# Loading most constants of a small language-model tower after the embedding's gathers, on one Trainium2 core

## The chip, the cores and the metric

The kernel runs on 1 core of one Trainium2 chip. The metric is the device time of one execution in microseconds (us). A core has TensorE (PE, with its weight loads PEld), VectorE (DVE), ScalarE (ACT), GpSimd (POOL) and SyncE (SP); 16 DMA engines move data between HBM and the on-chip memory, from queues that SyncE and GpSimd fill.

## The reference

Two sequences of 1024 token ids go through an embedding and two layers of model width 192. Cut to what matters here:

```python
h = tok(x)                      # gather rows of 64 from a table of 32000, project to 192, divide by rms, times norm_w
h = h + attn0(layernorm(h))     # 12 heads of 16, softmax over 1024 keys
h = h + moe0(layernorm(h))      # 8 experts, top 1
h = h + mamba(layernorm(h))     # convolution over 4, a scan of 8 x 8 states, gate
h = h + block1(layernorm(h))    # attention, mlp, 4 experts, top 2
```

```python
def _L0_tok_ref(token_ids, basin_coords, proj_w, norm_w):
    basin = basin_coords[token_ids]
    emb = jnp.einsum('bsk,dk->bsd', basin, proj_w)
    rms = jnp.sqrt(jnp.mean(emb * emb, axis=-1, keepdims=True) + EPS)
    return emb / rms * norm_w
```

## The kernel before

The 2048 tokens are 16 blocks of 128, one token per partition, and four groups of four blocks. The hidden state H stays on chip through the whole kernel. The work is a list of phases that each engine goes through in its own order; between phases an engine drains its own pipeline and the engines find each other by semaphores, and some places in the list are meeting points for all five engines.

The embedding is the first phase. SyncE loads the 2048 indices (idx_in), then FIRST_LOADS (the identity, the projection and the bias rows, counted on `first_consts`), then LOADS, 24 constants for all later stages, counted on `consts`. All of them go into SyncE's one DMA queue in that order. VectorE clamps the indices. GpSimd then issues 16 indirect DMAs (line 314), one for each block: 128 rows of 64 numbers, 256 bytes each, from the table in HBM; four of them make up a group's semaphore, `gathered0` to `gathered3`.

For each group TensorE waits for its four gathers and transposes the four blocks (line 324); the first transpose of all also waits for `first_consts`. ScalarE copies the result out of PSUM (line 338), and TensorE projects each block (line 329). VectorE copies each projected block into H (line 305), ScalarE sums its squares (line 341) and takes the root (line 342). VectorE finishes a group one group later: a reciprocal (line 294), the scaling by norm_w (line 296) and the layer norm's statistics (line 352).

At the phase's end VectorE and TensorE wait for all of LOADS:

```python
def consts_loaded(eng):
    eng.wait_ge(sem("consts"), 16 * len(LOADS))
```

The next phases are the first layer norm (lines 366 to 394), the projections of queries and keys (`qkv_*`, from line 413), in which SyncE loads the first heads' operands from one place on chip to another (`load_head`, line 495), and attention (`attn_*`, lines 511 to 747). After it comes the output projection (`wo_pe`, `wo_act`, `wo_dve`), the first that reads a constant of the later stages, wo0. Both layers' attentions use the same functions, with l = 0 and l = 1.

Sizes of the constants follow from their shapes in 4-byte numbers: ident 128 x 128, projT 64 x 192, rows 128 x 972, wqkv 128 x 2 x 384, wv 128 x 2 x 192, wo 96 x 2 x 192, w_in 128 x 2 x 392, w_x 128 x 3 x 72, ones 128 x 128; the index block is 128 x 16.

Of the kernel before, what the change touches and what calls it, by code (L numbers as in the profile page):

```python
# [19 lines left out]
NG = T // G  # L20
# [54 lines left out]
def build(nc, A, out):  # L75
    ctx = ExitStack()
    with ctx:
        def sb(name, shape, dt):
            return ctx.enter_context(nc.sbuf_tensor(name, shape, dt))
# [3 lines left out]
        def sem(name):  # L83
            if name not in sems:
                sems[name] = ctx.enter_context(nc.semaphore(name))
            return sems[name]
# [26 lines left out]
        wqkv = [sb(f"wqkv{l}", [P, DC, 2 * D], F32) for l in range(2)]  # L113
        wv = [sb(f"wv{l}", [P, DC, D], F32) for l in range(2)]
        wo = [sb(f"wo{l}", [DH, DC, D], F32) for l in range(2)]
        wr = [sb(f"wr{l}", [P, DC, E], F32) for l, E in enumerate((E0, E1))]
        upper = sb("upper", [P, P], F32)
        ones = sb("ones", [P, P], F32)
        smask = sb("smask", [P, 2, P], F32)
        iota = sb("iota", [P, P], F32)  # L120
# [3 lines left out]
        order = sb("order", [P, E0], F32)  # L124
        w_in = sb("w_in", [P, DC, DI + NS], F32)
        w_x = sb("w_x", [P, IC, 72], F32)
        b_x = sb("b_x", [72, 1], F32)
# [122 lines left out]
        def barrier(eng, k):  # L250
# [5 lines left out]

        FIRST_LOADS = [(ident[:, :], A["ident"]), (projT[:, :], A["projT"]), (rows[:, :], A["rows"])]
        LOADS = [(c96[:, :], A["c96"]), (c128[:, :], A["c128"]),
                 (wqkv[0][:, :, :], A["wqkv0"]), (wv[0][:, :, :], A["wv0"]), (wo[0][:, :, :], A["wo0"]),
                 (wqkv[1][:, :, :], A["wqkv1"]), (wv[1][:, :, :], A["wv1"]), (wo[1][:, :, :], A["wo1"]),  # L260
                 (wr[0][:, :, :], A["wr0"]), (wr[1][:, :, :], A["wr1"]), (tokc[:, :], A["tokc"]), (pcol[:, :], A["pcol"]), (spare[:, :], A["spare"]),
                 (order[:, :], A["order"]), (upper[:, :], A["upper"]), (ones[:, :], A["ones"]),
                 (smask[:, :, :], A["smask"]), (iota[:, :], A["iota"]), (w_in[:, :, :], A["w_in"]), (w_x[:, :, :], A["w_x"]), (b_x[:, :], A["b_x"]),
                 (b_z[:, :], A["b_z"]), (w_out[:, :], A["w_out"]), (ssum[:, :, :], A["ssum"])]


        def embed_sp(sp):
            sp.dma_start(idx_in[:, :], A["x"]).then_inc(sem("idx_loaded"), 16)
            for dst, src in FIRST_LOADS:
                sp.dma_start(dst, src).then_inc(sem("first_consts"), 16)  # L270
            for dst, src in LOADS:
                sp.dma_start(dst, src).then_inc(sem("consts"), 16)

        def first_loaded(eng):
            eng.wait_ge(sem("first_consts"), 16 * len(FIRST_LOADS))

        def consts_loaded(eng):
            eng.wait_ge(sem("consts"), 16 * len(LOADS))

        def embed_dve(v):  # L280
            v.memset(epsc[:, 0:1], 1e-5)
            v.memset(epsc[:, 1:2], 1e-8).then_inc(sem("eps_set"), 1)
            c = Chain(v, sem("embed_dve"))
            v.wait_ge(sem("idx_loaded"), 16)

            c(v.tensor_scalar(idx_w[:, :], idx_in[:, :], 0.0, float(VOCAB), ALU.is_lt, ALU.mult))
            c(v.tensor_tensor(idx_f[:, :], idx_in[:, :], idx_w[:, :], ALU.add))
            v.tensor_scalar(idx[:, :], idx_f[:, :], 0.0, float(VOCAB - 1), ALU.max, ALU.min).then_inc(sem("idx_ready"), 1)
            first_loaded(v)
            o = ROW["norm_w"]  # L290

            def finish(g):
                v.wait_ge(sem("rms_root"), g + 1)
                c(v.reciprocal(rr_e[:, 4 * g:4 * g + 4], rr_e[:, 4 * g:4 * g + 4]))
                for b in range(4 * g, 4 * g + 4):
                    v.scalar_tensor_tensor(H[:, b, :], H[:, b, :], rr_e[:, b:b + 1], rows[:, o:o + D], ALU.mult, ALU.mult)\
                     .then_inc(sem("H_embedded"), 1)
                for b in range(4 * g, 4 * g + 4):
                    v.wait_ge(sem("H_embedded"), b + 1)
                    stats(v, b)  # L300

            for g in range(NG):
                for b in range(4 * g, 4 * g + 4):
                    v.wait_ge(sem("emb_projected"), b + 1)
                    v.tensor_copy(H[:, b, :], PS[:, 4 + b % 4, 0:D]).then_inc(sem("emb_evac"), 1)
                if g:
                    finish(g - 1)
            finish(NG - 1)
            consts_loaded(v)
# [39 lines left out]
        def stats(v, b):  # L349

            if b >= 0:
                v.bn_stats(ST[:, b, :], H[:, b, :]).then_inc(sem("blocks_seen"), 1)
# [165 lines left out]
        def turn_cx(pe, j):  # L518
            g, k = j // DC, j % DC
            for q in range(4):  # L520
                b = 4 * g + q
                src = CX[:, b % 8, b // 8 * D + k * DH:b // 8 * D + (k + 1) * DH]
                last = pe.transpose(PS[0:DH, j, q * P:(q + 1) * P], src, ident[:, :])
            last.then_inc(sem("cx_turned"), 1)
# [79 lines left out]
        def copy_cx(act, l, j):  # L604
            g, k = j // DC, j % DC
            act.wait_ge(sem("cx_turned"), j + 1)
            dst = CXT[:, k, g // 2 * S:(g // 2 + 1) * S].rearrange("p (j c w) -> p c j w", j=4, c=8)[:, g % 2 * 4:g % 2 * 4 + 4]
            act.activation(dst, PS[0:DH, j, :].rearrange("p (c j w) -> p c j w", c=4, j=4), ACT.Identity,
                           bias=c96[:, C96[f"bv{l}"] + k:C96[f"bv{l}"] + k + 1]).then_inc(sem("cxT_ready"), 1)
# [138 lines left out]


        def wo_pe(pe, l):  # L750
            pe.wait_ge(sem("norm_done"), NH)
            for j in range(4, NG * DC):
                turn_cx(pe, j)
            for b in range(NB):
                pe.wait_ge(sem("cxT_ready"), 4 * (b // 8) + 2 * (b % 2) + 2)
                pe.wait_ge(sem("cxT_ready"), min(b % 8 + 1, 8))
                if b >= 8:
                    pe.wait_ge(sem("wo_added"), b - 7)
                for k in range(DC):
                    last = pe.matmul(PS[:, b % 8, 0:D], CXT[:, k, b * P:(b + 1) * P], wo[l][:, k, :], start=k == 0, stop=k == 1)  # L760
                last.then_inc(sem("wo_projected"), 1)

        def wo_act(act, l):
            for j in range(4, NG * DC):
                copy_cx(act, l, j)

        def wo_dve(v, l):
            v.wait_ge(sem("bo_added"), 1)
            for b in range(NB):
                v.wait_ge(sem("wo_projected"), b + 1)  # L770
                v.tensor_tensor(H[:, b, :], PS[:, b % 8, 0:D], H[:, b, :], ALU.add).then_inc(sem("wo_added"), 1)
                if b and l == 0:
                    v.wait_ge(sem("wo_added"), b)
                    stats(v, b - 1)
            if l == 0:
                v.wait_ge(sem("wo_added"), NB)
                stats(v, NB - 1)
# [322 lines left out]
        def mlp_sp(sp, W):  # L1100
            w1, w2, bb1 = W
            sp.dma_start(W1s[:, 0, :], w1[0]).then_inc(sem("mlp_w0"), 16)
            sp.dma_start(W2s[:, 0, :, :].rearrange("p k n -> p (k n)"), w2[0]).then_inc(sem("mlp_w0"), 16)
            sp.dma_start(B1s[:, 0, :], bb1[0]).then_inc(sem("mlp_w0"), 16)
# [268 lines left out]
        def attention(l, n=0, gain=None, bias=None):  # L1373
            return [
                ln(n, gain, bias),
                dict(pe=lambda e: qkv_pe(e, l, n), act=lambda e: qkv_act(e, l), dve=lambda e: qkv_dve(e, l),
                     pool=lambda e: qkv_pool(e, l), sp=lambda e: qkv_sp(e, l)),
                dict(pe=lambda e: attn_pe(e, l), act=lambda e: attn_act(e, l), dve=lambda e: attn_dve(e, l),
                     pool=lambda e: attn_pool(e, l), sp=lambda e: attn_sp(e, l)),
                dict(pe=lambda e: wo_pe(e, l), act=lambda e: wo_act(e, l), dve=lambda e: wo_dve(e, l)),  # L1380
            ]

        PHASES = [
            dict(sp=embed_sp, dve=embed_dve, pool=embed_pool, pe=embed_pe, act=embed_act),
            *attention(0),
            *clear(1), ln(1), router(0, 1),
# [8 lines left out]
                 sp=lambda e: mlp_sp(e, [A[f"mlp_{k}"] for k in ("w1", "w2", "b1")])),  # L1395
# [125 lines left out]
```

## Time and profile before

| what | us |
|---|---|
| median of three runs | 1365.4 (1361.73 to 1366.31) |
| the profiled execution | 1364.35 |
| its span, first to last instruction | 1362.5 |

The profile is of one execution, and its times count from the span's start. Over the span TensorE is busy for 85%, VectorE for 53%, ScalarE for 50% and GpSimd for 20%. The embedding ends, and the first layer norm begins, at about 44 us; the first output projection begins at 376.85 us. The mean granted TensorE clock is 0.921 of full speed over the span, and 1.00 throughout the embedding. SyncE's DMA queue is called q1 hardware_dynamic, GpSimd's q0 software_dynamic, and the queues that bring instructions are q8 and q14.

### The profile page before, as it was taken

To read this page: it belongs to the slowest core of one execution; us is meant where nothing else is said; L and a number is where in the kernel's file an instruction comes from. 1 tells how busy PE (TensorE), PEld (TensorE's weight loads), DVE (VectorE), ACT (ScalarE), POOL (GpSimd) and SP (SyncE) were. 2 spreads that over 40 slices of the span, in tenths; PEclk is the share of its full clock that TensorE was granted. 3 is DMA by queue.
4 is the path that set the end of the run, shared out by engine and by line. 5 is a ranking of instruction groups with operands and counts; after the bars stand their busy time and mean duration, and the time that the engine had idled before them with its cause. 6 is when DMAs were issued, how large, how long until landed. Compare 5 with 4: busy or idle time off the path is not lost. (4 is left out here: it accounts for less than half of the span.)

```text
span 1362.5 us, 23025 instructions
## 1 busy us (share of the span) xinstructions
PE 1156.6 (85%) x7632; PEld 671.9 (49%) x7632; DVE 715.8 (53%) x1251; ACT 686.8 (50%) x1335; POOL 268.8 (20%) x460
## 2 busy tenths in 40 slices
PE   3789999999983999757448999999998985699992
PEld 2453333333382888621225333333336665488882
DVE  2688888888443000046467888888851135100003
ACT  2457777777830333236035777777784221333330
POOL 4223110011002344210012311111101000444431
PEclk9989999999975999978669999999999995799997
DMA  7032222222013466410213222222201011466665
GB/s 104 2 46 36 37 36 32 32 32 35 2 47 96 150 189 196 124 31 9 61 46 47 28 34 36 35 35 35 35 2 36 1 47 47 140 195 192 194 186 167
DMA packets 63253, 96.63 MB, mean 71 GB/s; under 512 B 21132, under 2 KB 41236, under 8 KB 62932
## 3 DMA queue, kind: packets, MB, share of 16 engines
q1 hardware_dynamic: 55972, 81.32, 26.4%
q0 software_dynamic: 7040, 13.90, 3.7%
q8 instruction: 35, 0.57, 0.2%
q10 hardware_dynamic: 176, 0.59, 0.1%
q14 instruction: 30, 0.25, 0.1%
HBM read 63.36 MB, written 13.24 MB: 56 GB/s over the span
## 5 line engine op out<-in xcount | busy, mean ns | idle before, releaser
L687 DVE TENSOR_REDUCE arena<-PS 128x1 f32<-128x1024 f32 x384 | 453.2, 1214 | 63.6 <-PE PS L533 63.4
L626 ACT ACTIVATE arena<-PS 128x512 f32<-128x512 f32 x768 | 420.5, 602 | 125.6 <-PE PS L546 117.5
L546 PE MATMUL PS<-arena 99*128 99x512 bf16 x768 | 261.2, 382 | 6.5 <-ACT arena L626 3.6
L533 PE MATMUL PS<-arena 96*128 96x512 bf16 x768 | 230.9, 382 | 10.4 <-DVE arena L447 8.0
L558 PE MATMUL PS<-arena 128*32 128x256 f32 x3072 | 206.2, 385 | 0.0
L1070 DVE TENSOR_TENSOR arena<-PS,arena 128x384 f32<-128x384 f32 x34 | 18.9, 557 | 303.0 <-PE PS L1011 303.0
L546 PEld LDWEIGHTS PS<-arena 99*128 99x128 bf16 x768 | 72.2, 96 | 169.2 <-ACT arena L626 93.2
L1011 PE MATMUL PS<-arena 128*128 128x192 f32 x816 | 141.7, 330 | 1.6 <-DVE arena L1070 1.6
L1011 PEld LDWEIGHTS PS<-arena 128*128 128x128 f32 x816 | 131.7, 190 | 12.8 <-issue 12.8
L558 PEld LDWEIGHTS PS<-arena 128*32 128x32 f32 x3072 | 80.4, 109 | 111.9 <-ACT arena L626 56.5
L1049 ACT ACTIVATE arena<-PS,arena 128x256 f32<-128x256 f32 x204 | 78.0, 481 | 85.1 <-PE PS L1001 85.1
L533 PEld LDWEIGHTS PS<-arena 96*128 96x128 bf16 x768 | 70.7, 98 | 84.8 <-DVE arena L687 20.5
L956 POOL DMA_INDIRECT arena<-xrows,arena x68 | 69.0, 1015 | 209.8 <-DVE arena L875 180.5
L648 POOL TENSOR_TENSOR arena<-arena,ones 128x8 bf16<-128x8 f32 x48 | 9.7, 202 | 459.7 <-DVE arena L687 459.6
L963 POOL DMA_INDIRECT yrows<-arena x68 | 67.2, 988 | 164.3 <-DVE arena L1070 153.9
L999 PE MATMUL PS<-arena 128*128 128x256 f32 x408 | 95.6, 385 | 0.0
L999 PEld LDWEIGHTS PS<-arena 128*128 128x128 f32 x408 | 76.5, 194 | 9.3
L394 PE MATMUL PS<-ident,arena 128*128 128x128 f32 x160 | 31.0, 380 | 58.1 <-DVE arena L371 58.1
L1039 ACT ACTIVATE arena<-PS,c 128x256 f32<-128x256 f32 x38 | 19.4, 562 | 82.6 <-PE PS L989 82.6
L394 PEld LDWEIGHTS PS<-ident,arena 128*128 128x128 f32 x160 | 28.5, 199 | 61.3 <-issue 32.9
L1001 PE MATMUL PS<-arena 64*128 64x256 f32 x408 | 53.2, 393 | 0.0
L989 PE MATMUL PS<-ident,arena 128*128 128x128 f32 x136 | 22.7, 293 | 26.6 <-DMA arena<-xrows,arena 25.2
(168 smaller groups left out, 1077.5 us busy)
## 6 DMA issues: line engine op xcount, KB each, us to landing
arena<-in_moe_w SPq DMA_DIRECT2D x68, 576.0 KB, 4.4
arena<-arena SPq DMA_DIRECT2D x96, 96.0 KB, 2.7
arena<-arena SPq DMA_DIRECT2D x96, 64.0 KB, 2.7
arena<-yrows SPq DMA_DIRECT2D x12, 384.0 KB, 5.6
arena<-in_moe_b SPq DMA_DIRECT2D x34, 96.0 KB
arena<-arena SPq DMA_DIRECT2D x96, 32.0 KB, 2.3
arena<-arena SPq DMA_DIRECT2D x192, 1.5 KB
xrows<-arena SPq DMA_DIRECT2D x2, 1536.0 KB, 6.6
```

What stands on the lines that cost most here:

```text
L394: last = pe.transpose(PS[:, j, q * P:(q + 1) * P], XT[:, b, both(k)], ident[:, :])
L533: last = pe.matmul(PS[:, SQ_BANK[x % 2] + half, :], KQ[1][s][0:KA, qb * P:(qb + 1) * P], KQ[0][s][0:KA, half * 512:(half + 1) * 512], star ...
L546: pe.matmul(PS[:, bank, :], KQ[0][s][:, kb * P:(kb + 1) * P], KQ[1][s][:, half * 512:(half + 1) * 512], start=True, stop=True).then_inc(se ...
L558: last = pe.matmul(PS[VW * j:VW * (j + 1), 7, 0:S // 4], VS[:, s, kb, :], PR[:, x % 8, j * (S // 4):(j + 1) * (S // 4)], start=kb == 0, st ...
L626: act.activation(PR[:, x % 8, half * 512:(half + 1) * 512], PS[:, sk_slot(x, half)[0], :], ACT.Exp, scale=HD ** -0.5).then_inc(sem("k_take ...
L687: v.tensor_reduce(MX[:, s, qb:qb + 1], PS[:, SQ_BANK[x % 2]:SQ_BANK[x % 2] + 2, :].rearrange("p a b -> p (a b)"), AX, ALU.max)\
L956: pool.indirect_dma_start(XIN[:, j % 2, r, :], None, XROWS[l], bass.IndirectOffsetOnAxis(ap=TOK[:, c:c + 1], axis=0))\
L963: pool.indirect_dma_start(YROWS[l], bass.IndirectOffsetOnAxis(ap=DEST[:, c:c + 1], axis=0), YB[:, j % 2, r, :], None)\
L999: pe.matmul(PS[:, 1 + f, 0:R], W1s[:, s, f * P:(f + 1) * P], XTT[:, s, f % 2, :], start=True, stop=False)
L1001: pe.matmul(PS[:, 1 + f, 0:R], w1_rest(s, f), rest(XTT[:, s, 1 - f % 2, :], f % 2), start=False, stop=True).then_inc(sem("mlp_up"), 1)
L1011: last = pe.matmul(PS[:, 7, r * D:(r + 1) * D], HT[:, s, f, r * P:(r + 1) * P], W2s[:, s, f, :], start=f == 0, stop=f == FC - 1)
L1049: act.activation(HT[:, s, f, 0:R], PS[:, 1 + f, 0:R], ACT.Gelu, bias=B1s[:, s, f:f + 1])\
```

## The change

LOADS is cut to what the first attention reads before its output projection: c96, c128, wqkv0, wv0 and ones (which moves up). The other 19 constants become LATE_LOADS, counted on a semaphore of their own, `late_consts`. SyncE issues them after it has seen all four groups of gathers arrive. TensorE, ScalarE and VectorE wait for all of them at the start of the output projection, in both layers.

```diff
         LOADS = [(c96[:, :], A["c96"]), (c128[:, :], A["c128"]),
-                 (wqkv[0][:, :, :], A["wqkv0"]), (wv[0][:, :, :], A["wv0"]), (wo[0][:, :, :], A["wo0"]),
-                 (wqkv[1][:, :, :], A["wqkv1"]), (wv[1][:, :, :], A["wv1"]), (wo[1][:, :, :], A["wo1"]),
+                 (wqkv[0][:, :, :], A["wqkv0"]), (wv[0][:, :, :], A["wv0"]), (ones[:, :], A["ones"])]
+        LATE_LOADS = [(wo[0][:, :, :], A["wo0"]), (wqkv[1][:, :, :], A["wqkv1"]), (wv[1][:, :, :], A["wv1"]), (wo[1][:, :, :], A["wo1"]),
                  (wr[0][:, :, :], A["wr0"]), (wr[1][:, :, :], A["wr1"]), (tokc[:, :], A["tokc"]), (pcol[:, :], A["pcol"]), (spare[:, :], A["spare"]),
-                 (order[:, :], A["order"]), (upper[:, :], A["upper"]), (ones[:, :], A["ones"]),
-                 (smask[:, :, :], A["smask"]), (iota[:, :], A["iota"]), (w_in[:, :, :], A["w_in"]), (w_x[:, :, :], A["w_x"]), (b_x[:, :], A["b_x"]),
+                 (order[:, :], A["order"]), (upper[:, :], A["upper"]), (smask[:, :, :], A["smask"]), (iota[:, :], A["iota"]), (w_in[:, :, :], A["w_in"]), (w_x[:, :, :], A["w_x"]), (b_x[:, :], A["b_x"]),
                  (b_z[:, :], A["b_z"]), (w_out[:, :], A["w_out"]), (ssum[:, :, :], A["ssum"])]
...
                 sp.dma_start(dst, src).then_inc(sem("first_consts"), 16)
             for dst, src in LOADS:
                 sp.dma_start(dst, src).then_inc(sem("consts"), 16)
+            for g in range(NG):
+                sp.wait_ge(sem(f"gathered{g}"), 64)
+            for dst, src in LATE_LOADS:
+                sp.dma_start(dst, src).then_inc(sem("late_consts"), 16)
...
+        def late_loaded(eng):
+            eng.wait_ge(sem("late_consts"), 16 * len(LATE_LOADS))
...
         def wo_pe(pe, l):
+            late_loaded(pe)
             pe.wait_ge(sem("norm_done"), NH)
...
         def wo_act(act, l):
+            late_loaded(act)
             for j in range(4, NG * DC):
...
         def wo_dve(v, l):
+            late_loaded(v)
             v.wait_ge(sem("bo_added"), 1)
```

## Rows read from the trace of the kernel before

**Rows 1.** Busy time by stretch: start:end length, busy us (instructions) per engine, clock, DMA, GB/s.

```profile
0.00:15.56 15.56, 0.00 (x0) 0.03 (x1) 0.61 (x5) 0.00 (x0) 9.77 (x14) 1.00 0.79 150
15.56:44.30 28.74, 15.84 (x48) 11.78 (x48) 15.77 (x52) 13.29 (x42) 5.70 (x7) 1.00 0.43 42
53.66:70.40 16.74, 16.71 (x48) 6.37 (x48) 7.16 (x11) 10.01 (x19) 7.58 (x10) 1.00 0.14 17
```

**Rows 2.** TensorE in order of time: start, us, instruction [idle before, releaser].

```profile
15.56 1.03 PE L324 MATMUL PS<-ident,arena 128*64 128x128 f32 x4 [15.56 <-DMA arena<-in_coords,arena]
...
23.62 1.06 PE L324 MATMUL PS<-ident,arena 128*64 128x128 f32 x4 [2.08 <-DMA arena<-in_coords,arena]
...
29.30 1.06 PE L324 MATMUL PS<-ident,arena 128*64 128x128 f32 x4 [1.02 <-DMA arena<-in_coords,arena]
...
33.90 1.06 PE L324 MATMUL PS<-ident,arena 128*64 128x128 f32 x4
```

**Rows 3.** TensorE's waits to 44 us: waiter, releaser, us in total, times, longest.

```profile
PE PS L324 <- DMA arena<-in_coords,arena: 18.7, 3, 15.6
```

**Rows 4.** VectorE in order of time, at the embedding's end.

```profile
43.11 1.13 DVE L352 BATCH_NORM_STATS2 arena<-H 128x6 f32<-128x192 f32 x4
...
44.82 1.03 DVE L366 BATCH_NORM_AGGREGATE arena<-arena 128x2 f32<-128x6 f32 x14 [0.24 <-issue]
```

**Rows 5.** GpSimd in order of time, first and last of its 16 gathers.

```profile
3.25 1.10 POOL L314 DMA_INDIRECT arena<-in_coords,arena  x1 [2.81 <-DVE arena L288]
...
22.14 0.94 POOL L314 DMA_INDIRECT arena<-in_coords,arena  x1 [0.30 <-issue]
```

**Rows 6.** The embedding's gathers, line 314: issue to landing.

```profile
DMA to landing us min/median/max: 6.3/7.4/12.1
```

**Rows 7.** The experts' gathers, line 956 (128 rows of 768 bytes): issue to landing.

```profile
DMA to landing us min/median/max: 2.5/3.6/8.6
```

**Rows 8.** DMA queues from 0 to 34 us: packets, MB, share of 16 engines.

```profile
q0 software_dynamic: 512, 0.53, 38.2%
q1 hardware_dynamic: 3556, 3.02, 33.8%
```

**Rows 9.** DMA queues from 5 to 10 us.

```profile
q1 hardware_dynamic: 696, 0.95, 76.5%
q0 software_dynamic: 58, 0.06, 15.4%
```

**Rows 10.** DMA queues from 0 to 5 us.

```profile
q1 hardware_dynamic: 486, 0.55, 39.6%
```

**Rows 11.** DMA queues from 25 to 27.5 us.

```profile
q0 software_dynamic: 57, 0.06, 76.9%
q1 hardware_dynamic: 94, 0.05, 10.1%
```

**Rows 12.** DMA throughput from 30 to 34 us, in 40 slices of 0.1 us.

```profile
GB/s 17 29 33 21 9 4 0 0 0 0 0 0 0 0 0 0 0 0 0 0 0 0 0 0 0 0 0 0 0 0 0 0 0 0 0 0 0 0 0 0
```

**Rows 13.** SyncE's DMA issues in order of time.

```profile
4.82 0.43 SPq L272 DMA_DIRECT2D wo<-in_wo  x1
...
24.98 0.36 SPq L272 DMA_DIRECT2D ssum<-in_ssum  x1
66.46 15.42 SPq L495 DMA_DIRECT2D arena<-arena  x24
```

**Rows 14.** TensorE in order of time, at the output projection.

```profile
376.85 3.42 PE L760 MATMUL PS<-wo,arena 96*128 96x192 f32 x20
```

**Rows 15.** DMA queues from 10 to 15 us.

```profile
q0 software_dynamic: 115, 0.13, 58.7%
q1 hardware_dynamic: 747, 0.60, 42.6%
```

**Rows 16.** DMA from 40 to 46 us: throughput in 40 slices, and its only queue.

```profile
GB/s 0 0 0 0 0 0 0 55 0 0 0 0 0 0 0 0 0 0 0 0 0 0 0 0 0 0 0 0 0 0 0 0 0 0 0 0 55 0 0 0
...
q14 instruction: 2, 0.02, 1.0%
```

## The prediction, made before the change was run

> **What bounds the kernel now.** I read the stage table first, then TensorE's, GpSimd's, SyncE's and VectorE's instructions in order of time, and last the DMA queues in short stretches. The kernel is a chain of stages, each of which needs all of the one before: the first layer norm needs the statistics of all 16 blocks of H, attention needs all of the norm. So a microsecond cut from the embedding is a microsecond cut from the end, unless a later stage waits for something that doesn't move with it.
>
> In its first 15.56 us TensorE does nothing while the DMA engines are 79% busy [rows 1]. Then it takes four groups of rows, whose transposes start at 15.56, 23.62, 29.30 and 33.90 [rows 2]. Before the first three it stands idle for gathered rows, 18.7 us in all [rows 3]; the fourth has no idle time before it, so its rows were there and TensorE was still busy with the third. VectorE closes the embedding with the last statistics, at 43.11 + 1.13 = 44.24 us [rows 4]. From the fourth group's start to there is 44.24 - 33.90 = 10.34 us.
>
> GpSimd is not late: it issues its 16 gathers at an even (22.14 - 3.25) / 15 = 1.26 us each [rows 5]. What is late is the rows: a gather here lands 7.4 us after its issue (median, at best 6.3) [rows 6], while the larger gathers of the experts' stage land after 3.6, at best 2.5 [rows 7]. Over the same time SyncE's queue moves 3.02 MB of constants [rows 8]. From 5 to 10 us that queue holds 76.5% of the engines' time and the gathers 15.4% [rows 9].
>
> **What the change does, part by part.**
>
> *Fewer loads ahead of the gathers.* The loads that stay are, from their shapes, x 8, ident 64, projT 48, rows 486, c96 and c128 20.5, wqkv0 384, wv0 192 and ones 64 KB: 1266.5 KB, or 1.30 MB. The queue had moved 0.55 MB by 5 us [rows 10] and 0.95 MB from 5 to 10 us [rows 9], 1.50 by 10 us. The 0.20 MB that it would no longer have take 0.20 / 0.95 x 5 = 1.05 us, so the early loads are through at about 9.0 us. Until then nothing changes: the gathers are behind there too. In that time they moved some 46 of their 512 packets (58 from 5 to 10 us, four fifths of it) [rows 8, 9].
>
> *When the fourth group lands.* After 9.0 us the gathers have the DMA engines alone. The early bound is that of the issue: the last gather is issued at 22.14 [rows 5], and with the experts' median of 3.6 us [rows 7] it lands at 25.7. The late bound is that of the gathers' own pace. From 25 to 27.5 us SyncE's queue is down to 10.1%, and still only 57 gather packets move, 22.8 per us [rows 11]; at that pace the 466 left after 9.0 need 20.4 us and end at 29.4. Between the two decides what a packet costs: 76.9% of 16 engines for 2.5 us over 57 packets is 0.54 us each [rows 11]. Engines kept busy would move 29.6 per us, more than the 32 / 1.26 = 25.4 that GpSimd issues, so on average they catch up with the backlog of the first 9 us, but slowly, and TensorE waits for the slowest engine's share of a group, which no row shows singly. I take the middle of the bounds, 27.5.
>
> The Trainium skill (DMA: Bandwidth & Descriptors, section Queues, rings and completion order) says that each DMA engine takes its queues in turn, one packet from each. By that, SyncE's queue costs a gather packet at most one of its own packets, 0.765 x 5 x 16 / 696 = 0.088 us from 5 to 10 us [rows 9]; an engine has 512 / 16 = 32 gather packets, so 2.8 us in all, of which the moved 57% of the bytes are 1.6. The last gather, which now lands by 30.6 (the DMA engines are idle from there) [rows 12], would come at 29.0 and the gain be 33.90 - 29.0 = 4.9 us. The long landing times of [rows 6] beside [rows 7] speak against so little; the 0.54 us in a stretch with little other traffic speaks for it.
>
> *What follows the fourth group.* Issues 4 x 1.26 = 5.0 us apart leave TensorE time for its 4.60 us per group (29.30 to 33.90) [rows 2]. VectorE's work from 15.56 to the end is 15.77 us for four groups, under 4.0 each [rows 1], so it doesn't fall behind either. The 10.34 us behind the fourth group stay. The embedding ends at 27.5 + 10.3 = 37.8: a gain of 33.90 - 27.5 = 6.4 us, with bounds of 33.90 - 29.4 = 4.5 and 33.90 - 25.7 = 8.2.
>
> *The 19 late loads.* SyncE now waits for the four groups and issues the rest from 27.5 on. Queued behind them on SyncE are the head loads of attention; they start at 66.46 [rows 13], so 60.1 after the change. Before, the same issues ran from 4.82 to 25.34, with one other of about half a microsecond (ones) among them: 20.0 us, with the stalls of a full queue in them [rows 13]. At the pace of an issue without a stall, half a microsecond with its gap (the first of them takes 0.43), they would take 9.5. So they end between 37.0 and 47.5, and with the 5.3 us by which the engines now outlast the last issue (25.34 to 30.6) [rows 12, 13] are in by 53, 7 us before the head loads. Their cover is the layer norm and the projection, in which DMA is idle (17 GB/s from 53.66 to 70.40 [rows 1]); without that slack, each microsecond over 60.1 would be a microsecond of attention. Cost: nothing.
>
> *The waits.* TensorE, ScalarE and VectorE wait for the late loads ahead of the output projection, whose first product starts at 376.85 [rows 14], over 300 us after they are in. The two layers have three such waits each, on engines side by side. Below: nothing. Above: the gap between two issues on GpSimd, 0.30 us [rows 5], twice, 0.6 us. I take nothing, since each is met when it comes. The shorter wait for the early constants, at the embedding's end, is met too: all of them are in by 30.6 today, and no engine shows it as its stop.
>
> *Sum.* The profiled execution took 1364.35 us (span 1362.5). 1364.35 - 6.4 = 1357.95, so **1358.0**. The median of the runs shown is 1365.4, 1.05 above that execution; from it the same gain gives 1359.0.
>
> **Rivals.**
>
> *A. The gathers set their own pace.* The constants cost them little beyond the first 9 us. For: 22.8 packets per us from 25 to 27.5, and 115 / 5 = 23.0 from 10 to 15 us, when SyncE's queue still had 42.6% [rows 11, 15]; the pace didn't rise as the other traffic fell. Against: landing at twice the time of the experts' larger gathers. Price: the late bound, 1364.35 - 4.5 = 1359.85; at its worst, when the last gather comes at 30.6 as today, 1364.35 - 3.3 = 1361.05. The Trainium skill's rule of turns, above, would be of this kind, with 1364.35 - 4.9 = 1359.45.
>
> *B. Full catch-up.* The last gather lands 3.6 us behind its issue: 1364.35 - 8.2 = 1356.15. For: 29.6 packets per us are possible. Against: the backlog at 9.0 us, 5 gathers issued (160 packets) and 46 moved, is 114 packets, and melts at only 4.2 per us.
>
> *C. The gain is lost behind SyncE.* The late loads hold the head loads up. It needs them to last past 60.1, that is 32 us for 1.72 MB; the 3.02 MB of before took about 30 beside the gathers. Price at that point: nothing; with 6.4 us more, all of the gain, 1364.35.
>
> *D. Slower: the late loads collide with instruction loading.* From 40 to 46 us the only DMA traffic is two packets of the instruction queue, at about 41.1 and 45.5 us [rows 16], and VectorE shows 0.24 us of idle time for nothing else at 44.82, in the aggregation ahead of the norm [rows 4]. Moved up by 6.4 they fall at 34.7 and 39.1, inside the late loads. If VectorE has to wait for such a packet, the nearest price is the longest landing of a gather in a crowded stretch, 12.1 us [rows 6]: 1364.35 - 6.4 + 12.1 = 1370.05. It makes the kernel slower from a delay of 6.4 us on, by over 0.3% from 10.5. Against: only 0.24 us of idle time stands beside them now, so they need not be what VectorE is about to execute.
>
> **How the numbers follow.** The forecast (fourth group between 26 and 29, a gain of 5 to 8 us) has 0.57; A 0.18; B 0.11; C and smaller losses together 0.08; D 0.06. A measurement of this kernel can tell about 0.3%, 4.1 us, from no change; so faster means under 1361.3. The forecast and B lie there, and A in most of its span (0.10 of 0.18): with little lost at the edges, faster 0.77. The rest of A and C are within 0.3%: 0.17. D is slower: 0.06. The range reaches down to B's 1356.15 less the 2.6 us by which the lowest run shown lies under the profiled execution, 1353.5, and up over A's worst and half of C's loss, 1363.0.
>
> **What would show it.** In the changed kernel's profile: transposes of the four groups near 12, 17, 22 and 27.5 us; the gathers' issues unchanged at 1.26 us; landing nearer 4 to 5 than 7.4; 10.3 us from the fourth group's start to the last statistics; SyncE's late issues between 27 and 48 with the head loads at about 60; everything behind shifted by the same 6.4. Wrong it would be if gather packets still took 0.5 us and moved at 23 per us from 10 to 25 us (A), if the first head load came later than 60 (C), or if VectorE stood idle for its own instructions between 34 and 45 (D).

## The result and the profile after

| | before | changed |
|---|---|---|
| median of 12 runs each, us | 1363.88 (1358.9 to 1366.7) | 1359.26 (1356.35 to 1362.29) |
| the profiled execution, us | 1364.35 | 1358.05 |
| its span, us | 1362.5 | 1356.2 |
| last statistics of the embedding end at, us | 44.24 | 39.35 |

The ratio is 0.997, with a 95% interval of 0.9956 to 0.9983: the kernel is 2.3 to 6.0 us faster, by the medians 4.6. In the profile the embedding ends 4.89 us earlier. The 12 runs of each kernel spread over 6 to 8 us, so below the effects are read from the embedding's end in each trace, and the runs' ratio stands beside it. Two traces can differ there by half a microsecond with nothing changed that would explain it (the first group below starts at 12.36 in one trace and at 12.98 in another), so smaller steps are not read as effects.

From the embedding's VectorE code on, the line numbers are 6 to 9 higher in the changed kernel: its transposes are line 330, its gathers 320. TensorE in order of time (start, us, instruction, idle time before it), to be held against [rows 2]:

```profile
12.36 1.03 PE L330 MATMUL PS<-ident,arena 128*64 128x128 f32 x4 [12.36 <-DMA arena<-in_coords,arena]
15.41 2.93 PE L335 MATMUL PS<-projT,arena 64*128 64x192 f32 x8 [2.02 <-ACT arena L344]
18.27 1.06 PE L330 MATMUL PS<-ident,arena 128*64 128x128 f32 x4
21.43 2.92 PE L335 MATMUL PS<-projT,arena 64*128 64x192 f32 x8 [2.10 <-ACT arena L344]
24.28 1.06 PE L330 MATMUL PS<-ident,arena 128*64 128x128 f32 x4
...
29.01 1.06 PE L330 MATMUL PS<-ident,arena 128*64 128x128 f32 x4
```

Before, three groups had idle time before them, put down to a DMA. Now only the first has. The other three have no idle time at all: TensorE still works on the group before. Inside the first two groups TensorE waits 2.02 and 2.10 us for ScalarE. In the kernel before these waits were 2.02 and 0.68 us, with a wait for rows after the first and ahead of the second. The second of ScalarE's table loads ran from 22.50 us, most of it while TensorE waited for the rows of the second group:

```profile
18.61 2.92 PE L329 MATMUL PS<-projT,arena 64*128 64x192 f32 x8 [2.02 <-ACT arena L338]
25.36 2.92 PE L329 MATMUL PS<-projT,arena 64*128 64x192 f32 x8 [0.68 <-ACT arena L338]
...
22.50 1.28 ACT L342 ACT_TABLE_LOAD   x1
```

ScalarE in the changed kernel, in order of time:

```profile
13.48 1.28 ACT L344 ACT_TABLE_LOAD   x1 [13.48 <-PE PS L330]
14.77 0.59 ACT L344 ACTIVATE arena<-PS 64x512 f32<-64x512 f32 x1
...
19.30 1.28 ACT L348 ACT_TABLE_LOAD   x1
20.59 0.30 ACT L348 ACTIVATE arena<-arena,epsc 128x4 f32<-128x4 f32 x1
20.80 0.57 ACT L344 ACTIVATE arena<-PS 64x512 f32<-64x512 f32 x1
```

ScalarE loads a function table for its first copy, and another for the first square root. The second group's copy (20.80) now stands behind the second load. So the groups are 5.91, 6.01 and 4.73 us apart.

The gathers themselves. Landing, to be held against [rows 6]:

```profile
DMA to landing us min/median/max: 4.9/5.2/5.7
```

The median understates what the groups gain, since a group starts when its last gather has landed. Read for each gather alone, the last ones of the four groups land 8.3, 11.4, 12.1 and 9.2 us after their issue before, and 5.0, 5.6, 5.7 and 4.9 now. The kernel before starts its second group at 23.62, when its last gather is in (12.15 + 11.4 = 23.55), and its third at 29.30 (17.15 + 12.1 = 29.25).

The DMA queues from 5 to 10 us [rows 9], from 10 to 15 [rows 15], and from 15 to 20 and 20 to 25 us:

```profile
q1 hardware_dynamic: 718, 0.73, 56.5%
q0 software_dynamic: 90, 0.10, 35.5%
...
q0 software_dynamic: 130, 0.14, 88.7%
...
q0 software_dynamic: 119, 0.12, 85.5%
...
q0 software_dynamic: 134, 0.14, 90.0%
```

SyncE's queue is silent from 10 us on. The gathers move 25.5 packets per us (383 in 15 us), which is GpSimd's pace, not the 22.8 of [rows 11]. But their packets still take 85% or more of the engines' time by this count, some 0.55 us for a packet. This is a mean over packets of two sizes: 64 of the 130 from 10 to 15 us hold under 512 bytes.

The rest of the prediction's places: SyncE's late loads and head loads [rows 13], and VectorE at the embedding's end [rows 4].

```profile
27.17 0.33 SPq L275 DMA_DIRECT2D wo<-in_wo  x1
...
35.33 0.36 SPq L275 DMA_DIRECT2D ssum<-in_ssum  x1
60.85 15.42 SPq L501 DMA_DIRECT2D arena<-arena  x24
```

```profile
38.22 1.13 DVE L358 BATCH_NORM_STATS2 arena<-H 128x6 f32<-128x192 f32 x4
...
39.93 1.04 DVE L372 BATCH_NORM_AGGREGATE arena<-arena 128x2 f32<-128x6 f32 x14 [0.24 <-issue]
```

SyncE's first late load, at 27.17, also dates the landing of the last gather (22.23 + 4.9 = 27.1), since SyncE waited for nothing else.

### The profile page after: what moved, and what is told of

Read it like the earlier page. It is cut to its first block and busy times, and to the rows that moved or that the text cites. A ratio compares the mean times of both kernels' runs of the same rounds, so it can differ in the third digit from the quotient of the medians.

```text
span 1356.2 us, 23031 instructions
## 1 busy us (share of the span) xinstructions
PE 1154.7 (85%) x7632; PEld 668.6 (49%) x7632; DVE 716.0 (53%) x1251; ACT 686.2 (51%) x1335; POOL 269.5 (20%) x460
## 5 line engine op out<-in xcount | busy, mean ns | idle before, releaser
L539 PE MATMUL PS<-arena 96*128 96x512 bf16 x768 | 230.9, 381 | 10.5 <-DVE arena L453 8.0
L998 PE MATMUL PS<-ident,arena 128*128 128x128 f32 x136 | 22.8, 294 | 26.9 <-DMA arena<-xrows,arena 25.7
```

The source lines that it names most:

```text
L539: last = pe.matmul(PS[:, SQ_BANK[x % 2] + half, :], KQ[1][s][0:KA, qb * P:(qb + 1) * P], KQ[0][s][0:KA, half * 512:(half + 1) * 512], star ...
```

## The experiments

Two questions were open after the trace. Is it the order of the traffic that gains, and not the split or the shorter wait? And why does the fourth group start at 29.01, though its rows were in by 27.17?

| kernel | last statistics end at, us | gathers land after, us | ratio to before, 95% interval |
|---|---|---|---|
| before | 44.24 | 7.4 | |
| changed | 39.35 | 5.2 | 0.9956 to 0.9983 |
| late loads not held back | 43.78 | 7.7 | 0.9976 to 1.0012 |
| before, table loaded early | 43.93 | 7.9 | 0.9980 to 1.0006 |
| changed, table loaded early | 38.02 | 5.3 | 0.9937 to 0.9978 |
| all constants late | 37.89 | 3.5 | 0.9950 to 0.9986 |
| all late, table loaded early | 36.18 | 3.6 | 0.9931 to 0.9966 |
| the same, norm_w alone of the rows early | 36.05 | 3.5 | 0.9940 to 0.9972 |
| changed, a pause after the fourth gather | 39.36 | 3.5 | one run |
| changed, one row gathered for all | 43.99 | 9.7 | one run |

Each ratio is to runs of the kernel before made beside it. A single run's time tells nothing here, so of the last two only the trace is read.

**The late loads not held back.**

```diff
-            for g in range(NG):
-                sp.wait_ge(sem(f"gathered{g}"), 64)
             for dst, src in LATE_LOADS:
```

> The changed kernel, but SyncE issues the late loads at once, without waiting for the gathers: the split into two semaphores and the later waits are kept, the order of the traffic is almost that of before. If the gain comes from traffic kept away from the gathers, the embedding's last statistics end at about 44 us as before (changed kernel: 39.35) and the time is that of before within 0.3%. If it comes from the shorter wait for constants at the embedding's end, the last statistics still end near 44 but the first layer norm would follow sooner, and the time would lie near the changed kernel's. A cost of the added waits would show as a time above that of before.

The last statistics end at 42.65 + 1.13 = 43.78 us, gathers land as late as before, and three groups wait for rows again (18.2 us in all), as in [rows 3].

```profile
DMA to landing us min/median/max: 6.3/7.7/11.5
...
42.65 1.13 DVE L356 BATCH_NORM_STATS2 arena<-H 128x6 f32<-128x192 f32 x4
```

The ratio is 0.9994. So the gain comes from the order of the traffic: of its 4.89 us the split without the hold gives 0.46, no more than two traces differ by. The split and its six added waits cost nothing that shows.

**The kernel before, with the table loaded early.**

```diff
             act.wait_ge(sem("eps_set"), 1)
+            c(act.activation(sq_e[:, 0:1], epsc[:, 0:1], ACT.Sqrt, bias=epsc[:, 1:2]))
```

> The kernel before, with one square root of a single column put ahead of ScalarE's first wait for a transposed group, so that the table of the root is loaded while ScalarE has nothing to do; the two table loads of 1.28 us in the groups' chain go. Theory: in the kernel before the groups wait for rows, so this gains nothing: transposes of the second and third group stay at about 23.6 and 29.3, last statistics at 44.2, time within 0.3% of before. Rival: the loads stand in the chain of every version, and 1.3 to 2.6 us go here too (last statistics at 41.7 to 43).

ScalarE loads one table at 0.73 us and none later in the embedding. The third group starts at 29.00 (before: 29.30) with 1.07 us of idle time for its rows, and the end moves by 0.31 us:

```profile
29.00 1.06 PE L324 MATMUL PS<-ident,arena 128*64 128x128 f32 x4 [1.07 <-DMA arena<-in_coords,arena]
```

The rival's 1.3 to 2.6 us don't come; the ratio is 0.9993. In the kernel before, the table loads were covered by the waits for rows.

**The changed kernel, with the table loaded early.** The same added line.

> The changed kernel with the same early table load. Theory: since the change the groups no longer wait for rows after the first, but for ScalarE and TensorE, and the two table loads make the first two groups 5.9 and 6.0 us long instead of 4.7. Without them the first group starts at 12.36 as in the changed kernel, the fourth starts at 27.1 (when SyncE saw its rows land) instead of 29.01, and the last statistics end at 37.4 instead of 39.35: 1.9 us, about 0.14%. Rival: the fourth group waits for its rows until 29.0 anyway, and nothing changes.

```profile
12.98 1.03 PE L330 MATMUL PS<-ident,arena 128*64 128x128 f32 x4 [12.98 <-DMA arena<-in_coords,arena]
...
18.26 1.06 PE L330 MATMUL PS<-ident,arena 128*64 128x128 f32 x4 [0.58 <-DMA arena<-in_coords,arena]
...
23.09 1.06 PE L330 MATMUL PS<-ident,arena 128*64 128x128 f32 x4 [0.16 <-DMA arena<-in_coords,arena]
...
27.68 1.06 PE L330 MATMUL PS<-ident,arena 128*64 128x128 f32 x4
```

The same line that gains nothing clear before gains 1.33 us here (39.35 to 38.02, where 37.4 was expected). From the first group to the fourth it takes 14.70 us instead of 16.65, the 1.9 expected, but the first group came 0.6 us later in this execution. The second and third wait for their rows again, and only for 0.58 and 0.16 us. So the two bounds lie close together: without the table loads the rows set the starts of these groups, with them ScalarE.

**All constants late.** LOADS, too, is issued only after the four waits.

```diff
-            for dst, src in LOADS:
-                sp.dma_start(dst, src).then_inc(sem("consts"), 16)
             for g in range(NG):
                 sp.wait_ge(sem(f"gathered{g}"), 64)
+            for dst, src in LOADS:
+                sp.dma_start(dst, src).then_inc(sem("consts"), 16)
             for dst, src in LATE_LOADS:
```

> The changed kernel with c96, c128, wqkv0, wv0 and ones held back behind the gathers too: only the index block, ident, projT and rows (606 KB) go ahead of them. Theory: the lag of the gathers is built up by what loads beside the first ones, so the first group starts earlier than 12.36, at about 10.5, and with 16.65 us from the first group's start to the fourth's (as in the changed kernel) the fourth starts at about 27.2, the last statistics end at 37.5. Rival: landing 5.2 us after the issue is the gathers' own time with no other traffic; then the first group stays at 12 or later and the last statistics at 39.

```profile
10.90 1.03 PE L330 MATMUL PS<-ident,arena 128*64 128x128 f32 x4 [10.90 <-DMA arena<-in_coords,arena]
...
27.56 1.06 PE L330 MATMUL PS<-ident,arena 128*64 128x128 f32 x4
```

```profile
DMA to landing us min/median/max: 3.1/3.5/3.7
```

Landing falls to 3.5 us and the first group starts 1.46 us earlier than in the changed kernel. The fourth comes 16.66 us after the first, as there (16.65): the table loads are still in the chain. The first group and the end both come 0.4 us behind what was expected (10.5 and 37.5). The constants that the change left in front cost the gathers 1.7 us of landing. From 10 to 15 us the gathers' share is less than half, at the same number of packets:

```profile
q0 software_dynamic: 128, 0.13, 38.4%
```

That is 0.24 us for a packet (0.384 x 5 x 16 / 128), against 0.55 in the changed kernel, where the traffic of others had also ended by then.

**A pause after the fourth gather** asks why a packet takes longer there.

```diff
             for blk in range(NB):
+                if blk == 4:
+                    pool.wait_ge(sem("gathered0"), 64)
```

> The changed kernel, with GpSimd waiting before its fifth gather until the first four have landed, so that nothing is queued when it goes on at about 12.5 us. It costs time (last statistics about 40 to 42) and is run for one number. Theory: the 5.2 us of landing in the changed kernel is a queue left by the loads of the first 9 us, which never melts because the gathers are issued almost as fast as they are moved; after the pause the later gathers land in 3.5 us, as with all constants late, and their queue's share from 15 to 25 us falls from 85 to 90% to about 40%. Rival: a gather in this kernel takes 5 us whatever stands before it, and the share stays over 80%.

GpSimd issues the fifth gather at 11.92 us, 3.4 us late. The queue from 15 to 20 us, landing over all gathers, and landing over the twelve behind the pause are:

```profile
q0 software_dynamic: 125, 0.13, 38.9%
...
DMA to landing us min/median/max: 3.1/3.5/5.0
...
DMA to landing us min/median/max: 3.1/3.5/3.5
```

These are the theory's numbers: the first four gathers land after 4.4 to 5.0 us, the twelve behind the pause after 3.1 to 3.5, issued at the same pace as before. So the 5.2 us and the 0.55 us per packet are not a gather's own time. They are a lag that came with the early loads, that stayed through all 16 gathers of the changed kernel, and that one pause took away. Why it doesn't melt by itself no run shows: at 0.24 us a packet 16 engines would move 67 per us by an estimate (16 / 0.24), and GpSimd issues 25.5.

The price was expected as an end of 40 to 42 us. It ends at 38.23 + 1.13 = 39.36, that of the changed kernel: the last gather is issued 3.4 us later but lands only 2.0 us later (25.64 + 3.5 = 29.1 against 27.1), and there its group had to wait for TensorE until 29.01 anyway. That the two ends agree to a hundredth is luck.

**One row gathered for all tokens.**

```diff
-            v.tensor_scalar(idx[:, :], idx_f[:, :], 0.0, float(VOCAB - 1), ALU.max, ALU.min)...
+            v.tensor_scalar(idx[:, :], idx_f[:, :], 0.0, 0.0, ALU.max, ALU.min)...
```

> The changed kernel with all indices clamped to row 0 of the table (this changes the result: every token gets the first row's embedding). If the scatter of the rows over HBM makes a gather packet last 0.55 us, landing falls well under 5.2 us and the queue's share from 10 to 25 us well under 85%. If the standing queue makes it, or one row asked for again and again is no faster, both stay within a tenth.

Every token gets the first row, so the result is not the reference's. Neither reading holds: it is slower. From 15 to 20 us only 96 packets move, at about the changed kernel's share, and landing takes 9.7 us.

```profile
q0 software_dynamic: 96, 0.10, 89.7%
```

Gathering one row for all 128 partitions took longer here than scattered rows. That the scatter costs nothing is not shown by it, only that it is not the worst case.

**All late and the table early,** both edits together.

> All constants but the index block, ident, projT and rows behind the gathers, and the root's table loaded early: the two edits that each moved the last statistics to about 38 (37.89 and 38.02) together. Theory: with the tables out of the way and rows landing 3.5 us after their issue, only GpSimd's pace of 1.25 us per gather is left: first group at 10.9, fourth at 25.9 (when SyncE saw its rows), last statistics at 36.2, 3.1 us ahead of the changed kernel and 8.0 ahead of before; time about 0.5% under before. Rival: the two are the same microseconds, and the last statistics stay at about 37.9.

```profile
10.78 1.03 PE L330 MATMUL PS<-ident,arena 128*64 128x128 f32 x4 [10.78 <-DMA arena<-in_coords,arena]
...
15.88 1.06 PE L330 MATMUL PS<-ident,arena 128*64 128x128 f32 x4 [0.39 <-DMA arena<-in_coords,arena]
...
20.96 1.06 PE L330 MATMUL PS<-ident,arena 128*64 128x128 f32 x4 [0.42 <-DMA arena<-in_coords,arena]
...
25.98 1.06 PE L330 MATMUL PS<-ident,arena 128*64 128x128 f32 x4 [0.35 <-DMA arena<-in_coords,arena]
```

The groups are 5.10, 5.08 and 5.02 us apart, four issues of GpSimd, each with 0.4 us of idle time for rows: now the issue sets the pace. The end is 35.05 + 1.13 = 36.18, the expected 36.2. The median of 5 runs is 1353.66 us against 1360.74 of the kernel before on the same chip, a ratio of 0.9948 (0.9931 to 0.9966). By the embedding's end it is 3.17 us ahead of the changed kernel. By the runs it is ahead of the kernel before; its interval and that of the changed kernel (0.9956 to 0.9983) overlap.

**Only norm_w of the rows early,** on top of that.

```diff
-        FIRST_LOADS = [..., (rows[:, :], A["rows"])]
-        LOADS = [(c96[:, :], A["c96"]), ...
+        FIRST_LOADS = [..., (rows[:, 4 * D:NROW], A["rows"][:, 4 * D:NROW])]
+        LOADS = [(rows[:, 0:4 * D], A["rows"][:, 0:4 * D]), (c96[:, :], A["c96"]), ...
```

> As the one before, and of the bias rows only the last 204 of 972 columns (with norm_w, which the embedding needs) load ahead of the gathers, 102 instead of 486 KB; the other 768 columns come behind them with the early constants. If what loads beside the first gathers still costs, landing falls under 3.5 us and the last statistics end by 35.7. If 3.5 us is a gather's own time, the last statistics stay within 0.2 us of 36.2.

Landing stays at 3.5 us, the end at 34.92 + 1.13 = 36.05, within 0.2 us as the second reading has it. The 384 KB less ahead of the gathers buy nothing that shows. A likely reason, not tested, is that they were through in time: with all of the rows early SyncE's queue has moved 0.57 MB by 5 us and moves only 0.05 MB after that.

## Why the prediction held where it did, and where it missed

It forecast a gain of 6.4 us by one mechanism: traffic kept away from the gathers. The mechanism is shown, by the kernel that keeps the split and drops the hold (nothing clear gained) and by landing times of 7.4, 5.2 and 3.5 us as more constants are held back. The gain is smaller, 4.89 us in the trace, within its bounds of 4.5 and 8.2; the medians give 4.6. That the profiled execution took 1358.05 us, almost exactly the 1358.0 forecast, is luck: 1.41 of its 6.30 us lie behind the embedding, less than the 6 to 8 us by which the runs of one kernel differ.

*The landing of the fourth group.* Taken as 27.5, and 27.17 by SyncE's wait. The figure was the middle of two bounds, and that it came so close is partly luck: the early loads end at about 9.5 us, as their queue shows no packet from there to 10, not at 9.0; and of the backlog that was to melt slowly, nothing melts. Landing stays between 4.9 and 5.7 us for all 16 gathers, and the pause took the lag away at once. The 0.54 us, taken for what a packet costs, is not that: at the same number of packets it falls to 0.24. The limit of 29.6 packets per us that was worked out from it so has no ground. Of rival A's two signs one came, packets of 0.55 us, and one didn't: they moved at 25.5 per us, GpSimd's pace, so 22.8 was not the gathers' limit.

*The rule of turns.* The Trainium skill (DMA: Bandwidth & Descriptors, section Queues, rings and completion order) lets each engine take one packet from each queue in turn. Worked out with mean packets in the prediction, that gave 1.6 us of earlier landing and 29.0. The trace doesn't agree with that size: the last gather landed at 22.14 + 9.2 = 31.3 us before, when its semaphore was counted up (30.6 is only when the DMA engines fall idle), and lands at 27.1 now, 4.2 us earlier. Which part of the working was too small, no run here shows.

*The step that failed* is "issues 4 x 1.26 = 5.0 us apart leave TensorE time for its 4.60 us per group". The 4.60 was read from the third group to the fourth [rows 2], behind both table loads (16.68 and 22.50 us) and all waits for rows. In the changed kernel the first two groups take 5.91 and 6.01, more than the 5.0 between issues. The fourth group starts not when its rows land but 16.65 us after the first, at 29.01. That is 1.5 us over the 27.5 taken, and the whole of the difference between 6.4 and 4.89. Loading the table early shows it: the fourth group starts at 27.68, and the same line gains nothing clear in the kernel before. So the transposes expected near 12, 17, 22 and 27.5 came at 12.36, 18.27, 24.28 and 29.01. The Trainium skill (ScalarE: Activation LUTs, section What ACT_TABLE_LOAD costs) states about 1283 ns for a load; the trace agrees with 1.28 us, both times.

*What follows the fourth group.* 10.34 us taken, 39.35 - 29.01 = 10.34 found.

*The late loads.* They are issued from 27.17 to 35.33 + 0.36 = 35.69 us, none of them taking more than 0.46 us, before the earlier end of the 37.0 to 47.5 given, and are in by 38. The head loads start at 60.85, 25 us after the last issue; rival C is out. That the head loads moved by 5.61, 0.7 us more than the embedding, is open; in the kernel with the pause, whose embedding ends at the same time, they start at 61.83.

*The waits.* Nothing taken, nothing found (ratio 0.9994, 0.9976 to 1.0012, with the waits and without the hold).

*Rival D.* The two packets of the instruction queue now come between 36 and 37 us, beside the last late loads, and at about 41, behind them. VectorE's idle time in its aggregation is 0.24 us as before [rows 4]. No collision shows.

## What to carry to other kernels

Constants that nobody needs yet are not free because they are loaded "in the background". Beside these small gathers they left a lag of 1.7 us in every landing, long after the loads themselves were through; holding the loads back avoids it, and a pause took it away. When a wait is taken away, look at each instruction of the chain that it covered, the one-off ones such as table loads too, and read the chain's pace from all its links and not from the last pair. What a cure is worth depends on what else bounds the stage: the early table gains nothing clear in the kernel before, 1.33 us in the changed one, and together with the constants held back, worth 1.46 alone, 3.17.

## What the runs showed that was not expected

A packet of a gather of 128 rows of 256 bytes lasts 0.55 us, from start to end, while the lag of earlier loads stands and 0.24 without it, with no other traffic from 10 us on in either case and at the same number of packets. So the engines' share in the profile is not by itself a sign that they are at their limit. And 128 partitions that all ask for the same row were served more slowly, in one run, than 128 scattered ones: 96 packets in 5 us instead of 119 to 134, landing after 9.7 us instead of 5.2.
